# Attention with a residual graph layer: half of the mask applied by GpSimd after the exponential, the cast of x on ScalarE, degrees folded into x, the residual on GpSimd

**Trace summary.** The page is one execution under the profiler, slowest core; times in us unless marked ns, Lnnn a source line. Parts: engine busy times, 40 slices in busy tenths (PEclk is TensorE's granted clock), DMA queues, the critical chain, the costliest instruction groups (busy, mean ns, idle before and its releaser), DMA issues.

```text
span 965.0 us, 15492 instructions
## 1 busy us (share of the span) xinstructions
PE 878.4 (91%) x4672; PEld 545.2 (56%) x4672; DVE 785.5 (81%) x2393; ACT 753.1 (78%) x1869; POOL 97.1 (10%) x82
## 2 busy tenths in 40 slices
PE   3576899999999999999999999999999999999882
PEld 2465655656665655656565665656565665645331
DVE  6438785888888898989888898988888898887867
ACT  2015888888888888888888888888888888898971
POOL 6102020110100111010001111010011111010100
PEclk9876999999999999999999999999999999999997
DMA  4074926446563626456563626556562626455001
GB/s 130 25 104 58 124 41 89 57 67 100 77 100 54 86 58 87 83 67 100 77 100 50 87 53 92 86 67 100 77 97 49 87 56 89 67 77 79 2 23 43
DMA packets 48850, 71.51 MB, mean 74 GB/s; under 512 B 4992, under 2 KB 23424, under 8 KB 48768
## 3 DMA queue, kind: packets, MB, share of 16 engines
q1 hardware_dynamic: 48768, 70.54, 47.8%
HBM read 11.27 MB, written 8.39 MB: 20 GB/s over the span
## 4 chain that ended last, share of the span: by engine, by line
PE 72%; DVE 11%; ACT 3%; issue 3%; DMA 1%; DVEq 0%; SPq 0%
PE ps L288 23%; PE ps L452 11%; PE ps L436 10%; PE ps L439 10%; PE ps L416 10%; PE ps L319 8%; DVE neg_s L732 3%; DVE y L775 2%; ACT neg_s L549 1%; DVE stats L739 1%; ACT pt L541 1%; DVE yt_lo L679 1%; DMA q_stack<-c_rows 1%; DVE x_lo L656 1%; PE ps L424 0%
## 5 line engine op out<-in xcount | busy, mean ns | idle before, releaser
L549 ACT ACTIVATE neg_s<-neg_s,neg_max 128x512 f32<-128x512 f32 x512 | 368.6, 722 | 52.2 <-DVE neg_max L732 50.5
L732 DVE CUSTOM_DVE_ANT_0 neg_s<-ps,negmask 128x512 f32<-128x512 f32 x512 | 332.7, 687 | 70.2 <-PE ps L416 35.4
L541 ACT ACTIVATE pt<-ps 128x512 f32<-128x512 f32 x512 | 274.8, 592 | 19.4 <-PE ps L439 19.4
L439 PE MATMUL ps<-q_stack,k_stack 98*128 98x512 f32 x512 | 269.0, 583 | 2.4 <-DMA q_stack<-c_rows 2.2
L436 PE MATMUL ps<-negmask_t,ident_b 128*128 128x512 bf16 x512 | 199.4, 389 | 6.9 <-ACT pt L541 6.8
L416 PE MATMUL ps<-k_stack,q_stack 96*128 96x512 f32 x512 | 172.0, 411 | 8.1 <-DVE neg_max L732 6.5
L452 PE MATMUL ps<-pt,v 128*32 128x512 f32 x1024 | 137.0, 608 | 0.0
L416 PEld LDWEIGHTS ps<-k_stack,q_stack 96*128 96x128 f32 x512 | 98.3, 193 | 41.5 <-DVE neg_max L732 16.8
L436 PEld LDWEIGHTS ps<-negmask_t,ident_b 128*128 128x128 bf16 x512 | 49.4, 96 | 119.7 <-issue 85.7
L439 PEld LDWEIGHTS ps<-q_stack,k_stack 98*128 98x128 f32 x512 | 102.6, 200 | 3.5 <-DMA q_stack<-c_rows 3.0
L549 ACT ACTIVATION_READ_ACCUMULATOR neg_s<-neg_s,neg_max 128x1 f32 x512 | 100.4, 196 | 0.0
(11 more groups left out here) (94 smaller groups left out, 1368.2 us busy)
## 6 DMA issues: line engine op xcount, KB each, us to landing
q_stack<-stage_hi SPq DMA_DIRECT2D x64, 256.0 KB, 6.7
k_stack<-stage_hi SPq DMA_DIRECT2D x64, 256.0 KB, 8.2
x_raw<-in_x SPq DMA_DIRECT2D x32, 256.0 KB, 2.9
q_stack<-stage_lo SPq DMA_DIRECT2D x32, 256.0 KB, 5.6
k_stack<-stage_lo SPq DMA_DIRECT2D x32, 256.0 KB, 9.7
out<-res SPq DMA_DIRECT2D x16, 512.0 KB, 3.2
pt<-in_adj SPq DMA_DIRECT2D x1, 1024.0 KB, 5.8
q_stack<-c_rows SPq DMA_DIRECT2D x64, 8.0 KB, 1.8
```

The costliest lines, as they stand in the source:

```text
L439: nc.tensor.matmul(ps[:, bank, :], k_stack[parity(b)][0:KC, h, m * P:(m + 1) * P], q_stack[parity(b)][0:KC, h, :], start=False, stop=True) ...
L541: nc.scalar.activation(pt[:, u % PT_RING, n, :], ps[:, st_bank(u, n)[0], :], ACT.Exp).then_inc(p_exp, 1)
L549: nc.scalar.activation(neg_s[:, k % MS_RING, :], neg_s[:, k % MS_RING, :], ACT.Exp, bias=neg_max[:, parity(b), col], scale=-1.0, accum_out ...
L732: nc.vector.tensor_tensor_reduce(out=neg_s[:, k % MS_RING, :], in0=ps[:, SA + (k if k < 4 else k + 1 if k < 20 else k + 2) % 2, :], in1=ne ...
```

**Timings so far.**

| | before |
|---|---|
| device time, median of 3 | 965.57 us (964.88 to 966.25) |
| the profiled execution: time, span | 966.81 us, 965.0 us |
| TensorE busy over the span | 878.4 us (91%) |
| VectorE busy | 785.5 us (81%) |
| ScalarE busy | 753.1 us (78%) |
| GpSimd busy | 97.1 us (10%) |
| from 400 to 455 us (55 us): TensorE, VectorE, ScalarE, GpSimd busy | 53.79, 48.05, 46.89, 5.17 us |
| from 0 to 30, 30 to 60, 60 to 90 us: TensorE busy | 10.22, 21.40, 18.51 us |

**Reference program.**

```python
deg = adj.sum(axis=1)
d = where(deg > 0, rsqrt(deg), 0)
gcn = (adj * d[:, None] * d[None, :]) @ (x @ w_gcn) + b_gcn
y = layernorm(x + gcn)
q, k, v = split_heads(y @ w_qkv)                  # 8 heads of 32
s = q @ k.T * 32 ** -0.5
s = where(adj == 0, -inf, s)
p = softmax(s)                                    # 512 x 512 for each head and batch
o = merge_heads(p @ v) @ w_proj + b_proj
ln = layernorm(o) * gamma + beta
out = layernorm(y + o + ln)
```

**Patch.** Of the four 128-row blocks m of the transposed scores, blocks 0 and 1 are no longer masked by a matmul. They are exponentiated unmasked, and GpSimd then multiplies the tile, seen as 32-bit integers, by a tile of zeros and ones (`keep_t`). The ring `pt` has 5 units in place of 4, and the weighted sums stand in even slots, one slot later. The high part of x is written by ScalarE; it is scaled by the degree of its node, as is the low part, and adj is transposed once, unscaled; the second degree is applied where the graph layer's sum is taken from PSUM. The residual y + o is summed by GpSimd into `yb`, which takes the place of o in the norm's last step, and the store comes from `o`. The Newton steps of the second and third inverse root are on GpSimd. In the start, adj and x come in halves, x of the first batch is split before the weights, and the masks are made in slot 6 of the first step; the weights are split by ScalarE and GpSimd.

```diff
-    MS_RING, PT_RING = 4, 4
-    LN1_STEPS, LN2_STEPS = 12, 34
+    MS_RING, PT_RING = 4, 5
+    LN1_STEPS, LN2_STEPS = 12, 24
...
-        negmask_t = sb("negmask_t", [P, T, N], bf16)
+        keep_t = sb("keep_t", [P, T // 2, N], i32)
+        negmask_t = sb("negmask_t", [P, T // 2, N], bf16)
...
-                        nc.tensor.matmul(ps[:, bank, :], ident_b[:, :], negmask_t[:, m, :], start=True, stop=False)
+                        if m >= T // 2:
+                            nc.tensor.matmul(ps[:, bank, :], ident_b[:, :], negmask_t[:, m - T // 2, :], start=True, stop=False)
                         if u % (2 * T) == 0 and n == 0:
                             pe.wait_ge(c_loaded[g], upto(32, b, 32))
                         nc.tensor.matmul(ps[:, bank, :], k_stack[parity(b)][0:KC, h, m * P:(m + 1) * P],
-                                         q_stack[parity(b)][0:KC, h, :], start=False, stop=True).then_inc(st_made, 1)
+                                         q_stack[parity(b)][0:KC, h, :], start=m < T // 2, stop=True).then_inc(st_made, 1)
...
-                    pe.wait_ge(p_exp, upto(2 * UNITS, b, 2 * (g * 2 * T + 2 * m + 2)))
+                    if m < T // 2:
+                        pe.wait_ge(p_masked, upto(UNITS, b, 2 * (g * T + 2 * m + 2)))
+                    else:
+                        pe.wait_ge(p_exp, upto(2 * UNITS, b, 2 * (g * 2 * T + 2 * m + 2)))
                     for j in range(J):
-                        u = 2 * m + j // 2
+                        u = g * 2 * T + 2 * m + j // 2
                         h = g * J + j
                         last = nc.tensor.matmul(ps[j * HD:(j + 1) * HD, AV, :], v[:, parity(b), m, h * HD:(h + 1) * HD],
-                                                pt[:, u % PT_RING, j % 2, :], start=m == 0, stop=m == T - 1)
+                                                pt[:, (b * UNITS + u) % PT_RING, j % 2, :], start=m == 0, stop=m == T - 1)
...
-                    if s % 2 == 1:
-                        n = (s - 15) % 16 // 2
-                        weigh(i if s == 15 else minus(i, 1), n // T, n % T)
+                    if s % 2 == 0:
+                        weigh(minus(i, 1), s // 2 // T, s // 2 % T)
...
+            def at_hi_part(m):
+                act.wait_ge(adj_t_made, m + 1)
+                nc.scalar.activation(at_hi[:, m, :], ps[:, m, :], ACT.Copy).then_inc(at_hi_set, 1)
+            at_hi_part(0)
+            at_hi_part(1)
+            act.wait_ge(deg_step, 4)
             nc.scalar.activation(deg_root[:, :], deg[:, :], ACT.Sqrt).then_inc(root_made, 1)
-            nc.scalar.preload_act_table_set("natural_log_exp_and_others")
-            act.wait_ge(w_loaded, 16 * 7)
-            for hi, _, raw in weights:
-                nc.scalar.activation(hi, raw, ACT.Copy).then_inc(w_hi_set, 1)
-            act.wait_ge(w_lo_set, len(weights))
+            at_hi_part(2)
+            at_hi_part(3)
...
+            def x_hi_part(b, t):
+                if live(b):
+                    if t == 0:
+                        wait(act, gcn_sum, upto(2, b, 0))
+                    if t % 2 == 0:
+                        act.wait_ge(*x_ready(b, t // 2))
+                    nc.scalar.activation(x_hi[:, t, :], x_tiles(b, t // 2)[:, t % 2, :], ACT.Copy,
+                                         scale=d_inv[:, t:t + 1]).then_inc(x_hi_set, 1)
...
+            def at_lo_part(m):
+                dve.wait_ge(at_hi_set, m + 1)
+                nc.vector.tensor_tensor(at_lo[:, m, :], ps[:, m, :], at_hi[:, m, :].bitcast(f32),
+                                        ALU.subtract).then_inc(at_set, 1)
+            def make_masks():
+                nc.vector.tensor_scalar(negmask[:, :, :], adj_raw, 0.0, NEG, ALU.is_equal, ALU.mult)
+                dve.wait_ge(ident_made, 2)
+                nc.vector.tensor_copy(ident_b[:, :], ident[:, :])
+                nc.vector.tensor_scalar(keep_t[:, :, :], ps[:, 0:T // 2, :], 0.0, None, ALU.not_equal)
+                nc.vector.tensor_scalar(negmask_t[:, :, :], ps[:, T // 2:T, :], 0.0, NEG, ALU.is_equal,
+                                        ALU.mult).then_inc(consts_made, 1)
...
-                nc.vector.tensor_scalar(adj_row[:, t, :], adj_raw[:, t, :], d_inv[:, t:t + 1], None,
-                                        ALU.mult).then_inc(const_step, 1)
...
             def split_x(b, t):
                 if live(b):
-                    if t == 0:
-                        wait(dve, gcn_sum, upto(2, b, 0))
-                    if t % 2 == 0:
-                        dve.wait_ge(x_loaded, upto(32, b, 8 * t + 16))
-                    raw = x_raw[:, t % 2, :]
-                    nc.vector.tensor_copy(x_hi[:, t, :], raw).then_inc(x_hi_set, 1)
+                    raw = x_tiles(b, t // 2)[:, t % 2, :]
                     dve.wait_ge(x_hi_set, upto(T, b, t + 1))
-                    nc.vector.tensor_tensor(x_lo[:, t, :], raw, x_hi[:, t, :].bitcast(f32),
-                                            ALU.subtract).then_inc(x_split, 1)
+                    nc.vector.scalar_tensor_tensor(x_lo[:, t, :], raw, d_inv[:, t:t + 1], x_hi[:, t, :].bitcast(f32),
+                                                   ALU.mult, ALU.subtract).then_inc(x_split, 1)
...
-                    tiles = slice(2 * h, 2 * h + 2)
-                    nc.vector.tensor_tensor(y[:, parity(b), tiles, :].rearrange("p t d -> p (t d)"), ps[:, misc_bank(h), :],
-                                            xb[:, tiles, :].rearrange("p t d -> p (t d)"), ALU.add).then_inc(r_set, 1)
+                    for n in range(2):
+                        t = 2 * h + n
+                        last = nc.vector.scalar_tensor_tensor(y[:, parity(b), t, :], ps[:, misc_bank(h), n * D:(n + 1) * D],
+                                                              d_inv[:, t:t + 1], xb[:, t, :], ALU.mult, ALU.add)
+                    last.then_inc(r_set, 1)
...
-                        nc.vector.scalar_tensor_tensor(res[:, t, :], o[:, t, :], mean_var[1][:, t, 0:1], gamma[:, :],
+                        nc.vector.scalar_tensor_tensor(o[:, t, :], o[:, t, :], mean_var[1][:, t, 0:1], gamma[:, :],
                                                        ALU.subtract, ALU.mult).then_inc(ln2_step, 1)
                     for n in range(2):
                         t = 2 * h + n
-                        dve.wait_ge(ln2_step, upto(LN2_STEPS, b, 12 + 5 * h + n + 1))
-                        nc.vector.scalar_tensor_tensor(res[:, t, :], res[:, t, :], rstd[1][:, t:t + 1], o[:, t, :],
+                        dve.wait_ge(ln2_step, upto(LN2_STEPS, b, 8 + 4 * h + n + 1))
+                        nc.vector.scalar_tensor_tensor(o[:, t, :], o[:, t, :], rstd[1][:, t:t + 1], yb[:, parity(b), t, :],
...
-                    nc.vector.tensor_tensor(res[:, tiles, :], res[:, tiles, :], yb[:, parity(b), tiles, :],
-                                            ALU.add).then_inc(ln2_step, 1)
...
+            def add_o(b, h):
+                if live(b):
+                    pool.wait_ge(o_set, upto(2, b, h + 1))
+                    tiles = slice(2 * h, 2 * h + 2)
+                    nc.gpsimd.tensor_tensor(yb[:, parity(b), tiles, :], yb[:, parity(b), tiles, :], o[:, tiles, :],
+                                            ALU.add).then_inc(yo_set, 1)
+            def mask(b, u):
+                m = u // 2 % T
+                if live(b) and m < T // 2:
+                    for n in range(2):
+                        pool.wait_ge(p_exp, upto(2 * UNITS, b, 2 * u + n + 1))
+                        tile = pt[:, (b * UNITS + u) % PT_RING, n, :].bitcast(i32)
+                        nc.gpsimd.tensor_tensor(tile, tile, keep_t[:, m, :], ALU.mult).then_inc(p_masked, 1)
+            newton_n = [0]
+            def newton_link(ins):
+                newton_n[0] += 1
+                ins.then_inc(newton_step, 1)
+                pool.wait_ge(newton_step, newton_n[0])
+            def newton(b, n):
+                if live(b):
+                    done = (rstd2_set, rstd3_set)[n - 1]
+                    pool.wait_ge(ln2_root, upto(4, b, 2 * n))
+                    newton_link(nc.gpsimd.tensor_scalar(var_eps[n][:, :], mean_var[n][:, :, 1], EPS, None, ALU.add))
+                    newton_link(nc.gpsimd.tensor_tensor(rstd[n][:, :], root[n][:, :], root[n][:, :], ALU.mult))
+                    newton_link(nc.gpsimd.tensor_tensor(rstd[n][:, :], rstd[n][:, :], var_eps[n][:, :], ALU.mult))
+                    newton_link(nc.gpsimd.tensor_scalar(rstd[n][:, :], rstd[n][:, :], -0.5, 1.5, ALU.mult, ALU.add))
+                    nc.gpsimd.tensor_tensor(rstd[n][:, :], rstd[n][:, :], root[n][:, :], ALU.mult).then_inc(done, 1)
...
+                    if s in (7, 13):
+                        newton(minus(i, 2), 1 if s == 7 else 2)
+                    mask(*unit_of_slot(i, s))
+                    if s in (10, 12):
+                        add_beta(i, s // 2 - 5)
                     if s in (1, 6):
                         add_bias(first, s // 6)
```

(128 more changed lines are left out.)

59 lines of the change are left out of this document (23 added, 36 removed).

**Effect.** The edit cost 4.9% of the run time.

The changed kernel took 1013.34 us (1012.47 to 1015.86, 6 runs) against 965.42 us before (964.88 to 966.25, 6 runs): ratio 1.0493, 95% interval 1.0481 to 1.0506, so 48 us slower. The forecast was 900 us.

The account below looks back on a forecast made before the run. The chain of waits was taken to run mostly through TensorE, with about 6.5 us a batch on VectorE. Savings of 16 x (3.7 + 0.7) + 8 = 78 us, less 12 us for ScalarE, gave 900 us, between 870 and 940.

Parts of the forecast that it names:

- 3.7 us a batch for 16 mask matmuls: TensorE: 16 of 32 mask matmuls a batch removed, each advancing the chain of waits by 0.23 us.
- 0.7 us a batch for less work on VectorE: VectorE: casts, residual adds and inverse-root chains removed, net about 3.5 us a batch, 0.7 us of it on the path.
- 8 us for a shorter start: Start: no second transposing of adj, and x begun before the weights, put at 8 us.
- 12 us that ScalarE would take back: ScalarE: busy 775 us with 64 casts at 0.35 us, 48 us a batch against 50; coupling gives back 12 us.
- GpSimd's 32 us a batch: GpSimd: masking 21 us a batch, with bias, beta, residual and Newton steps about 32, under the 50 us batch.
- the rival with a multiply of 3 us: GpSimd: multiply takes 3 us, 59 us a batch; exponentials' ring fills, ScalarE and TensorE wait; 1037 us; chance of slower 0.07.

**Why the prediction was wrong.**

The forecast was 900 us, between 870 and 940: 966 us less 3.7 us a batch for 16 mask matmuls, 0.7 us a batch for less work on VectorE and 8 us for a shorter start, plus 12 us that ScalarE would take back. The masking on GpSimd was priced at nothing, because GpSimd's 32 us a batch lie under the 50 us of a batch. The kernel took 1013.3 us. Of the 113 us between the two, 68 are the masking's, and 46 are missing from the other terms: without any masking of blocks 0 and 1 the kernel took 945.6 us.

**The main cause: GpSimd's multiplies hold up VectorE's instructions, and four of these stand just ahead of row maxima for which TensorE waits.** In slot 14 the four last instructions of the last norm took 5.03 us instead of 1.38, against six multiplies in a row. TensorE then waited 2.6 us in each batch for a row maximum, and in most batches the granted clock went from 1.00 to 0.50 (1.2 GHz) afterwards, for 3.4 or 6.8 us. Two runs show it from both sides. With multiplies of the same number, length and place, but on tiles that nobody waits for (blocks 0 and 1 then stay unmasked), the kernel took 1011.3 us, against 1013.3 for the change. With all the work and all the dependences of the change, and GpSimd only told to start slot 14's multiplies after the norm's four instructions, it took 960.9 us. So that meeting in slot 14 is worth 52 of the 68 us by which the change exceeds the same kernel without the multiplies (945.6 us).

The batches show where. From one slot's first row-score matmul to the next slot's, a steady batch of the change and one with the added wait differ by more than 0.05 us in the median at two places only (worked out from the traces). From slot 15 to slot 0, where TensorE waits for the row maximum, it takes 5.63 us in every batch of the change and 3.68 with the added wait. From slot 0 to slot 1 it takes 4.41 us where the clock stays up, as with the added wait, 5.95 where it is at half for 3.4 us, and 6.9 to 7.4 where it is at half for 6.8 us. The wait itself is thus 1.95 us a batch, and the clock behind it up to 3 us more.

This is the step that failed. The sum had no term for what one engine does to another's instructions; it treated engines as independent as long as each has time left in a batch. By busy time GpSimd was what was forecast: 1.308 us for a multiply and 496.9 us in all, 31 us a batch against an estimate of 32, so the rival with a multiply of 3 us did not occur. TensorE waited for a masked tile once in the whole run, for 3.1 us, so the wait for GpSimd's results was not the cost.

The sign was in the trace before, hidden by means. The casts of x were booked at 0.464 us, the mean. The single instructions are 272 ns at least, 289 in the median and 1431 at most:

```profile
L654 DVE CAST x_hi<-x_raw x64: 272/289/1431, 22.8 to 797.2; 128x256 fp32r<-128x256 f32 x64
```

14 of the 64 began while GpSimd ran, and took 1.13 us in the mean; the other 50 took 0.285. The low part of x had five of 64 at 1.38 us, the others at 0.425. A batch had two such adds for x and two for y; the change added 16 multiplies and two adds.

Which instructions are held is plain after the change, by whether a GpSimd operation was running when they began (worked out from the trace; ns in the mean, number in brackets; c_parts are 128x16 tiles on the way to c_rows, bn_stats is the norm's statistics instruction):

```
VectorE instruction (after)          inputs                  GpSimd running   not running
last norm, o (tensor_scalar)         one tile in SBUF        1327 (56)        410 (8)
x_lo                                 two tiles in SBUF       1052 (29)        476 (33)
c_parts, low part                    two tiles in SBUF       1149 (12)        175 (20)
bn_stats of o                        one tile in SBUF         415 (33)        414 (95)
mask and row maximum                 PSUM and SBUF            685 (277)       683 (235)
graph layer's sum plus x             PSUM and SBUF            474 (46)        475 (18)
```

The Trainium skill, in the page "SBUF — State Buffer", section "SBUF: two separate sides", says the same of the ports: VectorE and GpSimd share one pair under an exclusive lock, taken for a whole instruction, and on VectorE's side instructions in a 2-port mode or with two SBUF inputs want it. The trace agrees: whoever reads PSUM, and bn_stats with its one input, pays nothing (685 against 683, 415 against 414 ns), and the held ones pay up to one GpSimd instruction. That the norm's tensor_scalar, with one tile, is in such a mode no run here shows; it is held.

**A matmul that need not be done saves 0.23 us of the path, 3.7 us a batch.** Right for most of the matmuls, wrong for the sum. With the mask back on TensorE for all blocks the kernel took 966.4 us, with blocks 0 and 1 not masked at all 945.6 us: 20.8 us, or 1.3 us a batch. Between these two kernels, by the distances from one slot's first row score to the next slot's (medians of ten steady batches, worked out from the traces), the eight distances that held the 16 matmuls are 3.3 us shorter together: six by 0.46 to 0.68 us, those that end at slots 14 and 15 by 0.12 and 0.18. But four distances that held none are 1.8 us longer, from slot 1 to 3 and from slot 7 to 9. There TensorE, being earlier, waits for others: 0.8 us a batch for ScalarE's exponentials (0.1 with the mask on TensorE), and 1.5 us for c_rows instead of 1.1. A term for each matmul says nothing about the next wait behind it.

**Less work for VectorE gives 0.7 us a batch on the path.** Wrong: it gave nothing. With everything of the change but the masking on GpSimd, VectorE is busy 64 us less than before and the kernel takes 966.4 us against 966.6 (ratio 1.0001, 0.9987 to 1.0016). A batch was 0.6 us longer. The wait that grew is TensorE's for c_rows (the rows with the logarithms of the sums, copied by VectorE), 1.1 us a batch instead of 0.1 in ten steady batches. The weighted sums used to stand in the odd slots, and now stand in the even ones. That the move of the weighted sums is the reason is argued from the order of the program and was not run by itself.

**A start shorter by 8 us.** Right: the first row score came 10.6 us earlier. With the mask on TensorE it was eaten by 8.0 us in the batches (761.4 against 753.4 us for fourteen) and 3.6 us in the drain, from the fifteenth batch's first row score to the end (139.8 against 136.2).

**ScalarE might give some back.** Its cast took 0.498 us where 0.35 was estimated, and it is busy 782 us against 775 estimated. Without the multiplies it is busy 47.8 of 53.5 us a batch, and TensorE waits 0.8 us a batch for its exponentials. That is about 13 us in 16 batches, by estimate, near the 12 us that the forecast took off.

The clock's own part, by the batches with and without a dip (58.3 and 55.6 us, 57.3 in the mean), is about 1.7 us a batch, some 20 us in the steady ones, estimated. It is part of the meeting's price: the dips in the batches went when the norm's four instructions no longer met slot 14's multiplies. What stays open is the drain: it takes 160.1 us after the change, 151.2 with the added wait, and 137.8 with no multiplies, and the clock is at half in it for 58, 42 and 26 us. The 13 us between the last two were not taken apart; they are nearly all that the multiplies still cost with the added wait (15 us).

**What to carry to other kernels.**

Before work is moved to GpSimd, list which VectorE instructions will run beside it and where their inputs lie. Those that read only SBUF and have two tile inputs, or are a tensor_scalar or a cast, waited here for up to a whole GpSimd instruction each; those that read PSUM did not. Spare time per batch doesn't answer it: GpSimd was busy 497 us in the change and 496 us with one wait more, which kept four instructions apart from its multiplies, and the kernel took 1013 and 961 us. Look at the minimum, median and maximum of an instruction, not at its mean: here a maximum three to five times the median was the meeting, already visible at a small load. And do not add the waits of a weight load and its matmul: they can be the same time.

**What the runs showed of the hardware.**

- A row of GpSimd instructions without gaps lets one VectorE instruction through for each of them: four took 5.03 us beside multiplies of 1.28 us. With gaps of 0.17 us between multiplies of 1.04 to 1.21 us the four took 2.31 us, and the kernel 951.8 us instead of 1011.3. The gap was not varied by itself: those multiplies were also shorter and read one tile.
- The hold falls mostly on VectorE, but not on it alone. The norm's instruction took 1327 ns in the mean instead of 410. GpSimd's multiplies of a tile by itself took 1.04 us, and 1.20 to 1.21 us in 28 of 256 cases, all beside the norm's four instructions; in the change 32 of 256 took over 1.34 us, up to 1.49, all beside a VectorE instruction with SBUF operands only, and the mean was 1308 ns.
- The tensor_scalar of 128x256 float32 is held though it takes 408 ns alone, as long as bn_stats of the same tile (414 ns), which isn't held: its length doesn't tell that it will be held.
- A multiply of an int32 tile by itself took 1062 ns in the mean, by another tile 1308 ns.
